# The loops over groups in the attention stage written out on TensorE, VectorE and GpSimd, and their waits on constants without an instruction behind them

**Profiler page.** One profiled execution on the slowest core, in us unless ns is written; L12 is line 12 of the kernel. 1 busy time (PEld: TensorE's weight loads), 2 busy tenths in 40 slices (PEclk: granted clock), 3 DMA queues, 4 the chain that ended last, 5 costly groups with the idle time before them and its releaser, 6 DMA issues.

```text
span 916.8 us, 24006 instructions
## 1 busy us (share of the span) xinstructions
PE 877.5 (96%) x8167; PEld 556.7 (61%) x8168; DVE 449.9 (49%) x776; ACT 583.0 (64%) x733; POOL 277.2 (30%) x423
## 2 busy tenths in 40 slices
PE   8989999999999999999999999999999999999994
PEld 5533333333333333333336888888888999999983
DVE  8644443443443344445356777657943444343432
ACT  4789999999999999999995423342322222222221
POOL 5043334333334333333431000000023454544542
PEclk9979999999999999999999999999999999999998
DMA  5435444655444655631202107010017884565522
GB/s 188 125 124 183 141 157 171 214 205 196 155 144 156 214 210 204 229 113 59 75 13 76 54 16 241 30 40 24 1 49 264 268 265 109 157 189 136 153 34 24
DMA packets 42027, 123.88 MB, mean 135 GB/s; under 512 B 7668, under 2 KB 23028, under 8 KB 35824
## 3 DMA queue, kind: packets, MB, share of 16 engines
q1 hardware_dynamic: 31152, 110.35, 35.0%
q0 software_dynamic: 7072, 9.72, 5.8%
q10 hardware_dynamic: 3744, 3.02, 1.0%
HBM read 74.03 MB, written 49.02 MB: 134 GB/s over the span
## 4 chain that ended last, share of the span: by engine, by line
PE 78%; ACT 10%; DVE 6%; issue 5%; DMA 1%; DVEq 0%; POOL 0%; POOLq 0%; ACTq 0%
PE ps L1736 18%; PE ps L1909 14%; PE ps L1689 13%; PE ps L1863 12%; ACT arena L957 8%; PE ps L1931 7%; PE ps L1876 6%; DVE ps L1188 4%; PE ps L1920 2%; PE ps L1630 2%; PE ps L1790 2%; PE ps L1890 1%; ACT arena L968 0%; DMA out<-arena,now_to 0%; PE ps L1820 0%
## 5 line engine op out<-in xcount | busy, mean ns | idle before, releaser
L957 ACT ACTIVATE arena<-ps 128x1024 f32<-128x1024 f32 x336 | 317.2, 1041 | 1.5 <-PE ps L1689 1.4
L1736 PE MATMUL ps<-arena 128*32 128x256 f32 x4096 | 264.8, 385 | 1.0 <-POOL arena L784 0.9
L784 POOL TENSOR_SCALAR_AFFINE_SELECT arena<-arena 128x512 f32<-128x512 f32 x240 | 150.6, 640 | 277.3 <-ACT arena L968 178.6
L1689 PE MATMUL ps<-arena 64*128 64x512 bf16 (+1 forms) x1280 | 184.4, 342 | 15.4 <-ACT arena L957 5.3
L1736 PEld LDWEIGHTS ps<-arena 128*32 128x32 f32 x4096 | 112.1, 109 | 103.5 <-issue 37.8
L1188 DVE COPY_PREDICATED ps<-keep,ps 128x512 f32<-128x512 int32 (+1 forms) x128 | 80.6, 630 | 160.8 <-PE ps L1689 160.8
L1689 PEld LDWEIGHTS ps<-arena 64*128 64x128 bf16 x1280 | 54.0, 94 | 169.1 <-ACT arena L957 80.0
L1909 PE MATMUL ps<-wr_all,x2T 128*128 x648 | 141.4, 362 | 2.1 <-ACT arena L1011 1.0
L968 ACT ACTIVATE arena<-ps 128x1024 f32<-128x1024 f32 x112 | 114.0, 1033 | 8.5 <-DVE ps L1188 3.0
L1909 PEld LDWEIGHTS ps<-wr_all,x2T 128*128 128x128 f32 x648 | 106.8, 189 | 19.3 <-issue 3.8
L1863 PE MATMUL ps<-x2T,wr_all 128*128 128x512 f32 x480 | 116.8, 393 | 1.3 <-issue 1.2
(11 more groups left out here) (198 smaller groups left out, 704.8 us busy)
## 6 DMA issues: line engine op xcount, KB each, us to landing
w_scr<-wr_all SPq DMA_DIRECT2D x24, 1280.0 KB, 7.3
wr_all<-w_scr SPq DMA_DIRECT2D x24, 1280.0 KB, 5.7
raw<-w_experts SPq DMA_DIRECT2D x24, 640.0 KB, 7.3
arena<-q_scr SPq DMA_DIRECT2D x64, 64.0 KB
o_scr<-arena SPq DMA_DIRECT2D x128, 32.0 KB, 1.6
arena<-o_scr SPq DMA_DIRECT2D x16, 256.0 KB, 4.0
raw<-w_shared SPq DMA_DIRECT2D x6, 640.0 KB, 4.2
q_scr<-parts SPq DMA_DIRECT2D x8, 384.0 KB, 2.8
```

The costliest lines, as they stand in the source:

```text
L784: nc.gpsimd.affine_select(out=dst, in_=src, compare_op=ALU.is_ge if own else ALU.is_gt, fill=0.0, base=0, pattern=[[0, REP], [-1 if own el ...
L957: nc.scalar.activation(prob[:, SLOT[unit(a, kt)], :, :].rearrange("p h q -> p (h q)"), score.rearrange("p b x -> p (b x)"), ACT.Exp, scale ...
L1689: return nc.tensor.matmul(ps[:, bank, :].rearrange("p (h q) -> p h q", h=2)[:, :, place * P:(place + tiles) * P], kst[r0:r0 + HALF, s, kt ...
L1736: last = nc.tensor.matmul(ps[32 * h:32 * h + 32, 6 + qc, a % 2 * QW:(a % 2 + 1) * QW], vst[:, s, kt, :], prob[:, SLOT[k], h, :], start=(no ...
```

**Timings so far.**

- median of 3 runs: 919.1 us (918.43 to 919.23)
- the profiled execution's own time: 918.53 us
- span of its profile: 916.8 us
- busy TensorE / ScalarE / VectorE / GpSimd: 877.5 / 583.0 / 449.9 / 277.2 us
- busy weight loads: 556.7 us
- granted clock of TensorE: 0.991 of full
- DMA queue q8, instructions: 37 packets, 0.61 MB
- DMA queue q14, instructions: 22 packets, 0.18 MB

**Task.**

```python
x = x + attn(layernorm(x), wq, wk, wv, wo)
# attn, H=32, HK=8, HD=8, W=128:
    scores = einsum('bhqd,bhkd->bhqk', q, k) / sqrt(HD)
    amask = where((j >= i - W) & (j < i), -1e10, 0.0)
    attn = softmax(scores + amask, axis=-1)
    out = einsum('bhqk,bhkd->bqhd', attn, v).reshape(Bb, Ll, Dm) @ wo
x = x + ffn(layernorm(x), w_router, wg, wu, wd, sg, su, sd)
# ffn: sum over the top 2 of 8 experts of silu(x wg) * (x wu) @ wd, and two shared experts
```

**Modification.**

```diff
         def wait_apart(eng, what, value):
 
             eng.wait_ge(what, value)
-            eng.sem_inc(apart, 1)
+            if not isinstance(value, int):
+                eng.sem_inc(apart, 1)
...
-            with pool.Fori(0, NG) as n_:
+            for n_ in range(NG):
                 for a in range(QP):
                     mask_pair(n_, a)
...
             LOOPED = SPLIT_PAIRS // 2 - 1
-            with dve.Fori(0, LOOPED) as it:
+            for it in range(LOOPED):
                 for s in range(2):
                     group(it * 2 + s, s, True)
...
-            with pe.Fori(0, NG // 2 - 1) as it:
+            for it in range(NG // 2 - 1):
                 group(it * 2, 0, it)
                 group(it * 2 + 1, 1, it)
             group(NG - 2, 0, NG // 2 - 1)
```

**Outcome.** New time over old: 0.9861, so faster.

The kernel after takes 905.7 us (median of 4 runs, 905.45 to 906.11) against 918.85 us for the kernel before beside it: a ratio of 0.9861 (95% interval 0.9849 to 0.9872). The profiled execution took 906.11 us with a span of 904.4 us, 12.4 us less than before. Lines behind 458 are numbered one higher after (L958 is L957 of before).

A forecast was written before the change was run, and what follows sets the result against it. The prediction took ScalarE to bound the attention, TensorE close behind. It counted 2.8 us for VectorE's looped groups, 2.9 us more, and at most some tenths elsewhere; 5.3 us was forecast, range from 910.5 us (forecast time and upper end not given).

The forecast's parts named there:

- The first step: In the attention, ScalarE bounds the kernel (48.91 of 50 us busy), so the change can win only what ScalarE still idles.
- The trial in the trace: VectorE's last groups, already written out, take 26.89 us against 27.17 looped; writing out ten more saves 2.8 us.
- the remaining term: Attention: sooner merges and no TensorE register work close ScalarE's remaining 0.19 us in about 15 groups, 2.9 us more.
- a floor of 26.7 us a group: In the attention, below 26.7 us a group ScalarE alone sets the time.
- a side term: Constant waits lose their increment; VectorE's waits, increments and issue gaps lie on the chain, so merges start sooner; no separate size.
- The register work of TensorE's loop: In the attention, its removal was expected to help close the remaining 0.19 us a group; no separate size.
- The feared slowdown: TensorE would have to fetch all its code while transfers fill the DMA engines; size and chance not in the text given.

**Why the forecast had the direction and missed the size.**

**The main cause.** VectorE's merge copies start sooner after TensorE's scores, because each copy now carries a wait itself, where a separate instruction of wait and semaphore increment stood ahead of it. With all three loops written out but the increments kept, the kernel took 916.13 us; without them it takes 905.7 us. With the increments dropped only at the merges and kept at every other wait it took 906.84 us; with them put back only ahead of the merge copies, 911.19 us. Of the 13.1 us gained (12.9 us against the median of 918.65 us measured beside that run), the increments are 10.4 us, 9.3 us of them at the merges (916.13 - 906.84), and the written-out loops 2.5 us. Writing out is also what lets the increments go in VectorE's ten looped groups, as only a wait on a constant drops its own. The increments' part shows by itself in the groups that VectorE had written out before: with their increments gone, TensorE still looped and GpSimd's loop written out, a late group took 26.34 us instead of 26.89.

**How the delay reaches the end.** ScalarE's exponentials pace this stage, and the tiles they read pass through three pairs of PSUM banks. For a merged tile the path is scores, a copy on VectorE, scores for the other half, a second copy. From the end of the first scores to the start of the second copy it was 1.62 us before, 1.56 us with loops written out and increments kept, 1.47 us with the increments put back ahead of the copies only, and 1.22 us after. The times go in the same order: 918.65, 916.13, 911.19 and 905.7 us. TensorE feels it too: its weight load for the other half's scores waited for the first copy for 0.45, 0.39, 0.30 and 0.17 us in these four kernels. Before, ScalarE lost 0.99 us a group in front of the exponentials for merged tiles, and after at most 0.1 us. That it is the small number of tile buffers which makes the path so tight is argued from the code; no run changed that number.

**The first step held, as far as the rows go.** The forecast said that ScalarE bounds the stage and that all the change can win is ScalarE's slack. After the change ScalarE is busy for 50.00 of 50 us of the attention, and TensorE for 48.72 us. A busy share of 50.00 still hides late starts, as is shown below: a group takes 26.33 us where its exponentials alone would need 25.8 us, so ScalarE is not quite alone in setting the time. The last exponential of the stage ends 12.0 us earlier, at 474.29 us instead of 486.32, out of 12.4 us less span.

**The trial in the trace held.** The forecast read 0.28 us a group, 2.8 us in all, for writing out VectorE's ten looped groups, from groups in the old trace that were written out already. With the increments kept, writing everything out gained 2.5 us, and groups took 26.90 us instead of 27.17.

**The step that failed** is the size of the remaining term. The forecast took the one gap named as idle, 0.19 us before one exponential, for everything that was left, and made it 2.9 us over about 15 groups, with a floor of 26.7 us a group. That remaining term fell from 26.89 to 26.33 us, 0.56 us a group, or 8.4 us over 15 groups. The idle column counts from the end of one record to the start of the next, and records of ScalarE overlap when they stream: one lasts 1.04 us but they start 0.905 us apart. A late start is hidden up to that overlap of 1.04 - 0.905 = 0.135 us (the exponential at 149.71 is 0.42 us late and has 0.27 us named), and gaps too short to be listed are hidden as well (the one at 143.83 is 0.29 us late and has none named). One group of the old trace had 0.27 us of named idle time and 0.99 us of late starts. The floor could have been worked out: a group has 29 activations by its rows (not 28, as the text ahead says), and 28 exponentials of 0.905 us and one smaller (128 x 512) of about 0.5 us are 25.8 us (to the start of the next it took 140.82 - 140.34 = 0.48 us before and 138.62 - 138.09 = 0.53 us after). Against 27.17 us measured, up to 1.3 us a group was to be had, and not the 0.28 + 0.19 = 0.47 us of the forecast. The change took 0.84 us of it; 0.5 us is left.

The old trace's busy time said as much: 48.91 of 50 us leaves 0.59 us of each 27.17 us group, twice the 0.27 us that was named as idle.

**The increments were taken as a side term.** The forecast saw that VectorE's waits and increments lie on the chain and gave them no price of their own. The old chain had one: from the end of the scores to the copy it was 0.32 us, 0.08 us of it waits, increments and register work on VectorE's sequencer and 0.24 us the issue gaps beside them. The groups that served as the trial had written-out loops, but still their increments, so they showed only the smaller half of the change. The runs show the delay ahead of a pair's first copy: a copy that carries its own wait started 0.04 us after the scores; with both waits and one increment in a single instruction in front of it, it started 0.18 us after them, and with two instructions of a wait and an increment each 0.27 us.

**What did not matter.** The register work of TensorE's loop was expected to help: with only VectorE's loop written out, and TensorE's and GpSimd's kept, the kernel took 906.08 us, the full gain within the intervals. With only TensorE's written out it took 914.83 us and with only GpSimd's 914.17 us, and there the groups that VectorE still looped stayed near 27.2 us; the gain was in VectorE's last groups, which waited with constants already and lost their increments, at 26.34 us a group.

**The feared slowdown did not come.** The strongest way to a slower kernel was that TensorE would have to fetch all its code while transfers fill the DMA engines. The instruction queue q8 moved 1.13 MB instead of 0.61 MB, with the DMA engines 0.52 busy in the attention, and ScalarE ran without a gap; the run that kept TensorE's loop moved 0.61 MB and had the same 26.33 us a group.

**What stays open.** With loops written out and increments kept, some groups took 27.15 us instead of 26.90; where that comes from wasn't settled. The 1.1 us between 906.84 us (increments at the other waits) and 905.7 us is open too: the intervals of the two ratios overlap (0.9854 to 0.9887 and 0.9849 to 0.9872), but every run of the one (906.55 to 907.35 us) lies above every run of the other (905.45 to 906.11 us), so a small cost of the other increments is not excluded. No run separates the time of the increment from that of a wait that stands apart, as the two are one instruction. And the chain of waits does not price the delay: with the increments put back ahead of the copies VectorE's copies had only 0.3% of the chain over 95 to 330 us, yet the kernel was 5.5 us slower. What holds the last 0.5 us a group was not looked into.

**What to carry to other kernels.**

On a path from one engine to another and back, let the instruction carry its own wait: increments and register operations between the wait and the work cost 0.11 us (0.59 - 0.48, the second copy of a pair) to 0.30 us (0.34 - 0.04, the first copy in the loop) each time here, and at eight copies a group the increments at the merges alone were 9.3 us, 1.0% of this kernel. To judge the slack of a streaming engine, compare the starts of its instructions with the start-to-start spacing of an undisturbed stretch, times their number, and not with the sum of its named gaps. When a trace seems to hold a trial of a change, check which parts of the change the trial has.

**What the runs showed of the hardware.**

With the increments kept, a wait and its increment, together an instruction of 0.02 us, took about 0.11 us of VectorE's sequencer up to the start of what follows (124.57 to 124.68 to 124.79 us), and two in a row added up. Before, in the loop, the same two waits with the register work between them took 125.28 - 124.98 = 0.30 us. A wait that stands alone but is fulfilled early cost nothing visible there: after the change one of the two waits ahead of a pair's first copy is still an instruction of its own; in the trace it ran at 122.87 us, 0.18 us before the scores' end at 123.05, and the copy started 0.04 us after that end all the same. ScalarE's exponentials of 128 x 1024 from PSUM lasted 1.04 us on average before the change (1.07 us in the gapless stream after it) and started 0.905 us apart in a full stream, so the records of neighbours overlap by 1.04 - 0.905 = 0.135 us.
